# Attention scores of two heads on two halves of the partitions, two late products of GpSimd moved ahead in the delta-rule layer

## The diff under test

The score stacks hold each pair of heads on two halves of the partitions: the even head in partitions 0 to 47, the odd one in 64 to 111, the keys in both; a score matmul contracts 48 rows (51 in the attention) and not 128, and the matmuls of two heads alternate. The query stack has half its size and isn't cleared, the key stack is cleared to ones; each group is loaded by 18 transfers, not 9. In the maxima an operation for query rows from 512 on takes 512 keys (or the rest) of two heads, not all keys of one. In the attention one exponential covers two heads from kt 4 on, the first pair of scores of each kt stands ahead of the value product of the kt before (over the bounds of groups too), and TensorE's loop over groups is unrolled. In the second layer GpSimd makes kq_decayed of chunks 6 and 7 after the scaling of k at the start of the turn and not among the last chunks; the load of w_conv stands ahead of the decay rows in the queue; one convolution step of VectorE moves from the solver's last level to behind it.

```diff
...
 QROWS = HD * len(PAIRS)
-STACK_DMAS = len(PAIRS) + 3
+STACK_DMAS = 2 * (len(PAIRS) + 3)
+SIDES = (0, P // 2)
...
-            m.qst = sb0("q_stack", [P, NH, T], BF16)
+            m.qst = sb0("q_stack", [P, NH // 2, T], BF16)
...
-    sp.wait_ge(m.s_cleared, group * 2 + 2)
-    row = 0
-    for parts in (3, 2, 1):
-        sp.dma_start(m.kst[row:row + HD * parts, group, :], m.scratch_k[0:parts, keys, :]).then_inc(m.s_stack[group % 4], 16)
-        row += HD * parts
-    for r, (a, b) in enumerate(PAIRS):
-        sp.dma_start(m.qst[HD * r:HD * (r + 1), REP * group:REP * (group + 1), :],
-                     m.scratch_q[a, heads, :].rearrange("(h d) t -> d h t", d=HD)).then_inc(m.s_stack[group % 4], 16)
+    pairs = slice(REP // 2 * group, REP // 2 * (group + 1))
+    sp.wait_ge(m.s_cleared, group + 1)
+    for side, base in enumerate(SIDES):
+        row = base
+        for parts in (3, 2, 1):
+            sp.dma_start(m.kst[row:row + HD * parts, group, :], m.scratch_k[0:parts, keys, :]).then_inc(m.s_stack[group % 4], 16)
+            row += HD * parts
+        for r, (a, b) in enumerate(PAIRS):
+            sp.dma_start(m.qst[base + HD * r:base + HD * (r + 1), pairs, :],
+                         m.scratch_q[a, heads, :].rearrange("(h e d) t -> e d h t", e=2, d=HD)[side]).then_inc(m.s_stack[group % 4], 16)
 
 
 def pool_clear_stacks(g, m, group):
 
-    g.memset(m.qst[:, REP * group:REP * (group + 1), :], 0.0).then_inc(m.s_cleared, 1)
-    g.tensor_copy(m.kst[:, group, :], m.k_ones[:, 0:1].broadcast_to([P, T])).then_inc(m.s_cleared, 1)
+    g.memset(m.kst[:, group, :], 1.0).then_inc(m.s_cleared, 1)
...
                     def score(bank, at, h, qt, lo, hi, first, last=False):
-                        return pe.matmul(ps[:, bank, at:at + hi - lo], m.qst[:, REP * i + h, qt * P:(qt + 1) * P], m.kst[:, i, lo:hi],
-                                         start=first, stop=last)
-                    if op == 0:
+                        rows = slice(SIDES[h % 2], SIDES[h % 2] + QROWS)
+                        return pe.matmul(ps[:, bank, at:at + hi - lo], m.qst[rows, REP // 2 * i + h // 2, qt * P:(qt + 1) * P],
+                                         m.kst[rows, i, lo:hi], start=first, stop=last)
+                    if op < 2:
+                        keys = (op + 1) * P
                         for h in range(REP):
-                            score(b, h * P, h, 0, 0, P, h == 0)
-                        mm = pe.matmul(ps[:, b, :], m.future[:], m.identb[:].unsqueeze(1).broadcast_to([P, REP, P]), start=False, stop=True)
-                    elif op == 1:
-                        for h in range(REP):
-                            score(b + h // 2, (h % 2) * 2 * P, h, 1, 0, 2 * P, h % 2 == 0)
+                            score(b + h % 2, (h // 2) * keys, h, op, 0, keys, h // 2 == 0)
                         for q in range(2):
-                            mm = pe.matmul(ps[:, b + q, :].rearrange("p (h n) -> p h n", h=2)[:, :, P:], m.future[:],
+                            mm = pe.matmul(ps[:, b + q, 0:2 * keys].rearrange("p (h n) -> p h n", h=2)[:, :, keys - P:], m.future[:],
                                            m.identb[:].unsqueeze(1).broadcast_to([P, 2, P]), start=False, stop=True)
                     elif op < 6:
                         qt, h0 = op // 2 + 1, 2 * (op % 2)
@@ -661,11 +658,13 @@
                         for q in range(2):
                             mm = pe.matmul(ps[:, b + q, qt * P:(qt + 1) * P], m.future[:], m.identb[:], start=False, stop=True)
                     else:
-                        qt, h = divmod(op - 6, REP)
-                        qt += 4
-                        score(b, 0, h, qt, 0, HALF, True, True)
-                        score(b + 1, 0, h, qt, HALF, (qt + 1) * P, True)
-                        mm = pe.matmul(ps[:, b + 1, qt * P - HALF:(qt + 1) * P - HALF], m.future[:], m.identb[:], start=False, stop=True)
+                        qt, h0, part = (op - 6) // 4 + 4, 2 * ((op - 6) // 2 % 2), op % 2
+                        lo, hi = (HALF, (qt + 1) * P) if part else (0, HALF)
+                        for q in range(2):
+                            mm = score(b + q, 0, h0 + q, qt, lo, hi, True, not part)
+                        if part:
+                            for q in range(2):
+                                mm = pe.matmul(ps[:, b + q, qt * P - HALF:(qt + 1) * P - HALF], m.future[:], m.identb[:], start=False, stop=True)
                     mm.then_inc(s_sc, 1)
...
-                if op == 0:
-                    dst, src = m.mpart[:, 0, h0:h0 + REP], ps[:, b, :].rearrange("p (h n) -> p h n", n=P)
-                elif op == 1:
-                    dst, src = m.mpart[:, 1, h0:h0 + REP], ps[:, b:b + 2, :].rearrange("p b (h n) -> p (b h) n", h=2)
+                if op < 2:
+                    dst = m.mpart[:, op, h0:h0 + REP].rearrange("p (h e) -> p e h", e=2)
+                    src = ps[:, b:b + 2, 0:2 * (op + 1) * P].rearrange("p b (h n) -> p b h n", h=2)
                 elif op < 6:
                     qt, h = op // 2 + 1, 2 * (op % 2)
                     dst, src = m.mpart[:, qt, h0 + h:h0 + h + 2], ps[:, b:b + 2, 0:(qt + 1) * P]
                 else:
-                    qt, h = divmod(op - 6, REP)
-                    qt += 4
-                    dst, src = m.mpart[:, qt, h0 + h:h0 + h + 1], ps[:, b:b + 2, :].rearrange("p b n -> p (b n)")[:, 0:(qt + 1) * P]
+                    qt, h, part = (op - 6) // 4 + 4, 2 * ((op - 6) // 2 % 2), op % 2
+                    if part:
+                        dst, src = mlate[:, qt - 4, h0 + h:h0 + h + 2], ps[:, b:b + 2, 0:(qt + 1) * P - HALF]
+                    else:
+                        dst, src = m.mpart[:, qt, h0 + h:h0 + h + 2], ps[:, b:b + 2, :]
                 dve.wait_ge(s_sc, n + 1)
                 dve.tensor_reduce(dst, src, AX.X, ALU.max).then_inc(s_max, 1)
...
+                step.link(dve.tensor_tensor(m.mpart[:, NC // 2:, lo:hi], m.mpart[:, NC // 2:, lo:hi], mlate[:, :, lo:hi], ALU.max))
...
-        UN = NC * REP
+        UN = NC // 2 * (REP + REP // 2)
+
+        def unit(kt):
+
+            return REP * min(kt, NC // 2) + REP // 2 * max(0, kt - NC // 2)
...
+            def score(i, kt, h, bank, done, w, last):
+                rows = slice(SIDES[h % 2], SIDES[h % 2] + QROWS + 3)
+                pe.matmul(ps[:, bank, 0:w], m.kst[rows, i, kt * P:(kt + 1) * P],
+                          m.qst[rows, i * (REP // 2) + h // 2, kt * P + done:kt * P + done + w], start=True, stop=last)
+
+            def mask(bank):
+                return pe.matmul(ps[:, bank, 0:P], m.identb[:], m.future[:], start=False, stop=True)
+
+            def two_heads(i, kt, pair):
+                cols = T - kt * P
+                heads = (2 * pair, 2 * pair + 1)
+                if kt < NC // 2:
+                    n = unit(kt) + 2 * pair
+                    banks = (2 * (n % 3), 2 * ((n + 1) % 3))
+                    pe.wait_ge(s_pr, i * UN + n + 2)
+                    for done in (0, HALF):
+                        w = min(HALF, cols - done)
+                        for bank, h in zip(banks, heads):
+                            score(i, kt, h, bank + done // HALF, done, w, done > 0)
+                    for bank in banks:
+                        mask(bank).then_inc(s_sc, 1)
+                else:
+                    n = unit(kt) + pair
+                    bank = 2 * (n % 3)
+                    pe.wait_ge(s_pr, i * UN + n + 1)
+                    for q, h in enumerate(heads):
+                        score(i, kt, h, bank + q, 0, cols, False)
+                    for q in range(2):
+                        mm = mask(bank + q)
+                    mm.then_inc(s_sc, 1)
+
+            def group(i, after=True):
 
                 for kt in range(NC):
-                    cols = T - kt * P
-                    for h in range(REP):
-                        n = kt * REP + h
-                        b0 = 2 * (n % 3)
-                        pe.wait_ge(s_pr, i * UN + n + 1)
-                        done = 0
-                        while done < cols:
-                            w = min(HALF, cols - done)
-                            mm = pe.matmul(ps[:, b0 + done // HALF, 0:w], m.kst[:, bass.ds(i, 1), kt * P:(kt + 1) * P],
-                                           m.qst[:, bass.ds(i * REP + h, 1), kt * P + done:kt * P + done + w],
-                                           start=True, stop=done > 0)
-                            if done == 0:
-                                mm = pe.matmul(ps[:, b0, 0:P], m.identb[:], m.future[:], start=False, stop=True)
-                            done += w
-                        mm.then_inc(s_sc, 1)
                     if kt:
-                        pv(kt - 1)
-                pv(NC - 1)
+                        two_heads(i, kt, 0)
+                        pv(i, kt - 1)
+                    two_heads(i, kt, 1)
+                if after:
+                    two_heads(i + 1, 0, 0)
```

(106 more changed lines are left out.)

## What the kernel has to compute

```python
# first layer: 32 query heads of width 8, 8 key heads, each shared by 4 query heads
q = (x @ wq).reshape(bsz, seqlen, 32, 8).transpose(0, 2, 1, 3)
k = jnp.repeat(k, 4, axis=1); v = jnp.repeat(v, 4, axis=1)
att = jnp.einsum('bhqd,bhkd->bhqk', q, k) / math.sqrt(8)
att = jnp.where(mask[None, None, :, :], -jnp.inf, att)      # causal
att = jax.nn.softmax(att, axis=-1)
y = jnp.einsum('bhqk,bhkd->bhqd', att, v)
# second layer: gated delta rule, 16 key heads, 32 value heads of width 128
def step(S, xs):
    qt, kt, vt, gt, bt = xs
    S = S * jnp.exp(gt)[..., None, None]
    kS = jnp.einsum('bhk,bhkv->bhv', kt, S)
    S = S + bt[..., None, None] * kt[..., :, None] * (vt - kS)[..., None, :]
    return S, jnp.einsum('bhk,bhkv->bhv', qt, S)
o = o * jax.lax.rsqrt(var + 1e-06) * norm_w * _silu(z)
x = x + s * g
```

## Where the time went without the edit

| what | us |
|---|---|
| median of three runs (lowest, highest) | 1955.36 (1954.08, 1955.39) |
| the profiled execution, its span | 1955.23, 1953.5 |
| TensorE, VectorE, ScalarE, GpSimd busy in it | 1776.9, 1403.9, 992.0, 705.0 |
| score matmuls of the maxima (L645), 104 to 300 us | 68.8 busy, 276 of 339 ns |
| reductions to the maxima (L817), 104 to 300 us | 130.4 busy, idle 47.1 before them |
| one exponential (L999) over 1024, 768, 512, 384, 256, 128 columns | 1.028, 0.815, 0.602, 0.495, 0.387, 0.278 |
| one chunk of kq_decayed on GpSimd (L1840, two products) | mostly 1.42, late ones 2.40 and 3.38 |
| one pow of rsqrt_outputs on GpSimd (L1834) | 1.67 |

### Its profile

One profiled execution on the slowest core, in us unless ns is written; L12 is line 12 of the kernel. 1 busy time (PEld: TensorE's weight loads), 2 busy tenths in 40 slices (PEclk: granted clock), 3 DMA queues, 4 the chain that ended last, 5 costly groups with the idle time before them and its releaser, 6 DMA issues.

```text
span 1953.5 us, 43878 instructions
## 1 busy us (share of the span) xinstructions
PE 1776.9 (91%) x14838; PEld 1285.0 (66%) x14838; DVE 1403.9 (72%) x2477; ACT 992.0 (51%) x2744; POOL 705.0 (36%) x874
## 2 busy tenths in 40 slices
PE   4578888888699999999999999999999999999997
PEld 3247663333555578768777687687777876877776
DVE  5977773111477487887878878878888788788886
ACT  1012225777222356556556565565565665655654
POOL 5640003110220306155263362551633625516335
PEclk9899998999899999999999999999999999999999
DMA  6645672000113201010010110100101101001010
GB/s 253 221 148 184 186 204 66 25 21 1 60 38 99 93 8 44 1 43 20 23 43 0 43 43 0 43 24 20 43 0 43 43 0 43 28 15 43 0 65 21
DMA packets 76372, 112.40 MB, mean 58 GB/s; under 512 B 24332, under 2 KB 57756, under 8 KB 73122
## 3 DMA queue, kind: packets, MB, share of 16 engines
q1 hardware_dynamic: 72810, 102.95, 15.8%
q0 software_dynamic: 3072, 8.39, 1.3%
q10 hardware_dynamic: 446, 0.48, 0.1%
HBM read 86.22 MB, written 28.73 MB: 59 GB/s over the span
## 4 chain that ended last, share of the span: by engine, by line
PE 51%; POOL 7%; ACT 6%; DVE 5%; issue 4%; DMA 0%; ACTq 0%; POOLq 0%; DVEq 0%; SPq 0%
PE ps L1324 9%; PE ps L1381 4%; PE ps L1515 3%; PE ps L1618 3%; POOL kq_decayed L1840 3%; PE ps L1371 3%; PE ps L1605 3%; PE ps L1620 3%; PE ps L1589 3%; ACT gmask_Q L1760 2%; PE ps L1594 2%; PE ps L1555 2%; PE ps L1398 2%; PE ps L1408 2%; PE ps L1425 2%
## 5 line engine op out<-in xcount | busy, mean ns | idle before, releaser
L1840 POOL TENSOR_TENSOR kq_decayed<-conv,decay_rows 128x256 f32<-128x256 f32 x238 | 213.7, 921 | 459.8 <-PE ps L1618 459.8
L1968 DVE SCALAR_TENSOR_TENSOR conv<-raw,tap_st,conv 128x1024 f32<-128x1024 f32 x202 | 280.8, 1390 | 3.6
L1324 PE MATMUL ps<-xnT,w_conv_st 128*128 128x512 f32 x544 | 248.3, 600 | 0.7 <-issue 0.7
L817 DVE TENSOR_REDUCE m_part<-ps 128x1 f32<-128x640 f32 (+7 forms) x176 | 174.6, 1025 | 49.9 <-PE ps L668 38.3
L999 ACT ACTIVATE probs<-ps 128x1024 f32<-128x1024 f32 (+7 forms) x256 | 145.9, 660 | 44.5 <-PE ps L934 24.1
L1324 PEld LDWEIGHTS ps<-xnT,w_conv_st 128*128 128x128 f32 x544 | 99.0, 192 | 102.0 <-issue 97.6
L1381 PE MATMUL ps<-w_z_st,xnT 128*128 128x256 f32 x512 | 150.4, 396 | 0.0
L1639 ACT COPY raw<-ps 128x512 f32<-128x512 f32 x136 | 80.7, 593 | 126.3 <-PE ps L1324 125.6
L904 POOL DMA_INDIRECT slot_outputs<-scratch_slots_y,token_slots x32 | 30.6, 956 | 283.9 <-POOLq L497 187.8
L1371 PE MATMUL ps<-w_out_st,xn_nat 128*128 128x256 f32 x544 | 126.0, 385 | 6.7 <-ACT xn_nat L1672 6.7
L1026 DVE COPY oT<-ps 128x1024 f32<-128x1024 f32 x8 | 9.8, 1224 | 158.2 <-PE ps L921 158.2
(11 more groups left out here) (356 smaller groups left out, 4362.9 us busy)
## 6 DMA issues: line engine op xcount, KB each, us to landing
decay_rows<-scratch_egc SPq DMA_DIRECT2D x17, 1024.0 KB, 4.2
w_conv_st<-in_w_conv SPq DMA_DIRECT2D x17, 512.0 KB, 5.2
scratch_slots_x<-yacc SPq DMA_DIRECT2D x8, 1024.0 KB, 14.7
slot_rows<-scratch_slots_x SPq DMA_DIRECT2D x16, 512.0 KB, 5.2
scratch_slots_y<-slot_outputs SPq DMA_DIRECT2D x16, 512.0 KB, 3.8
w_gate_up<-in_gu SPq DMA_DIRECT2D x8, 768.0 KB, 7.9
w_gate_up<-in_gu SPq DMA_DIRECT2D x32, 192.0 KB, 3.0
k_nat_decayed<-in_gu SPq DMA_DIRECT2D x22, 256.0 KB, 2.7
```

Source lines behind the costliest of these rows:

```text
L817: dve.tensor_reduce(dst, src, AX.X, ALU.max).then_inc(s_max, 1)
L1324: mm = pe.matmul(ps[:, 6 + n % 2, :], wc[:, k, (n // 2) * P:(n // 2 + 1) * P], m.xnT[:, k, (n % 2) * HALF:(n % 2 + 1) * HALF], start=k == ...
L1840: op = g.tensor_tensor(kqe[:, e, :, at], cv[:, 0:2, at], egr[:, e, at].unsqueeze(1).broadcast_to([P, 2, P]), ALU.mult)
L1968: op = dve.scalar_tensor_tensor(out=cv[:, t, :], in0=raw[:, t, at:at + T], scalar=tap[:, t, at:at + 1], in1=cv[:, t, :], op0=ALU.mult, op1 ...
```

## Forecast, written ahead of the run

TensorE was taken to bound the changed first-layer stretches, and its waits on GpSimd's tail to cost the second layer. Gains of 25 + 15 + 19 + 1 = 60 us gave 1895 us, range 1870 to 1924.

## Measured

About level: a run takes 0.44% more time than it did.

The kernel after takes 1963.68 us (median of 17 runs, 1958.84 to 1973.92), the kernel before 1955.41 (17 runs, 1950.93 to 1960.22): 1.0044 times as long, with a 95% interval of 1.003 to 1.0058. It is slower by about 8 us, where 60 us less were forecast. The profiled execution took 1966.61 us (span 1964.5).

A forecast was written before the change was run, and what follows sets the result against it.

The forecast's parts named there:

- The second layer: 16 turns of about 78 us: nearly all 19 us of TensorE's waits for output scaling go, and 1 or 2 more.
- GpSimd's two late products: Second layer: two kq_decayed products ahead of the last gates and rsqrt leave GpSimd's tail; nearly all 19 us go.
- the moved convolution step and weight load: Second layer: the convolution step ahead of X (5.5 us) and the earlier load add 1 or 2 us of gain.
- The first layer: TensorE bounds the changed stretches; gains of 25 us in the attention and 15 in the maxima and first mixture of experts.
- 25 in the attention: Attention, 309 to 500 us: overlapped scores free up to 50 us of TensorE; about 166 us expected, 25 gained.
- 15 in the maxima with the mixture of experts: 57 to 300 us: overlapped scores give 20 to 25 us of TensorE; VectorE's floor and transfers leave 15.
- the scores of two heads overlap as the four value products do: First layer: two heads on separate partition halves overlap, freeing up to 50 us in attention, 20 to 25 before it.
- The granted clock: First layer: TensorE bounds the changed stretches at a granted clock of 0.96 to 0.99.
- The exponentials were to set the pace: Attention: ScalarE's 145.9 us of exponentials, less some 10 us for sharing, plus bubbles at value products: about 166 us.
- strongest way to the other side: Halves don't overlap, doubled key stacks load later, two moved products delay decay rows: about 1965 us; chance of slower 0.04.

## Looking back

### Why the forecast of 60 us less was wrong

**The second layer: right.** The forecast took 19 us off for GpSimd's two late products and 1 us for the moved convolution step and weight load. The stretch after the attention fell by 20.2 us in the kernel after, and with the second layer's change alone the kernel took 1932.0 us, 0.9866 times before (0.984 to 0.9893). TensorE's waits for the scaling of o, 19.1 us, are gone from the trace. The convolution step is a wash: 5.5 us of waits for X went, and 5.5 us of waits for the convolution came.

**The first layer: wrong by its sign.** The forecast was 40 us less there, 25 in the attention and 15 in the maxima with the mixture of experts. The trace has 31 us more (4.5 before the mixture of experts, 5.7 in it, 21.0 in the attention). It failed in three steps.

1. *Overlap was priced without the changes between array shapes.* The forecast reasoned that the scores of two heads overlap as the four value products do, and that this frees up to 50 us of TensorE in the attention and 20 to 25 in the maxima. The overlap is real: the attention's score matmuls went from 99.3 to 56.5 us busy. But scores now use half of the array's rows and the masks between them all, and each change costs 0.10 us at full clock (a score of 512 columns to its mask: 0.22 us over all rows, 0.32 over 51; mask to next score: 0.06 and 0.16). For two heads of 512 columns overlap saves 0.21 us and two changes take 0.2: 0.54 us after, 0.56 in the kernel whose scores went over 72 rows. By these steps, an estimate, 1024 columns gain 0.2 us, 128 columns lose 0.16, and the sixteen pairs of a group together gain some 0.6 us, not 6. With the masks moved to the half of their own head (and half of the keys on the diagonal left unmasked), and nothing else changed, the attention fell from 209.4 to 192.1 us and the kernel from 1963.7 to 1950.2 us, 0.9983 times before (0.9961 to 1.0004): of the 21.0 us lost there, the changes and the clock that goes with them were 17.3. At full clock a group takes 24.7 us with the masks over the whole array and 23.5 with them on their half, so the changes alone are about 10 of the 17 (an estimate: 1.2 us for each of eight groups) and the clock the rest. In the maxima the changes took all that overlap gave: in seven steps of the mixture of experts at full clock the scores' busy time fell from 27.2 to 18.4 us, but TensorE's as a whole rose from 69.1 to 70.5. It changed shape 101 times in them, about 10 us at 0.10 us each, an estimate.

2. *The granted clock was taken as given.* The forecast named 0.96 to 0.99 and left it there. It was 0.50 for the whole of 57 to 104 us, 0.91 from 104 to 300 and 0.93 in the attention. With the kernel before and its order untouched, and the contraction of the scores cut from 128 rows to 72 (no change of shape, no overlap, only the attention's loop unrolled), the clock was low in the same way (0.50, 0.90, 0.90) and the kernel took 1975.7 us, 20 more. That TensorE is less busy is not the reason: with one more matmul over 128 rows behind each of the first 60 operations of the maxima it was busy 47 of 47 us, at 0.50. In the kernel after the attention's groups take 24.7 us where the clock is full and 25.9 to 27.1 where it dips: against seven groups of 24.7 that is 8.4 us. The first group, begun at 0.50, is the slowest (28 us from the first exponential to its copy, 23 before). But rows are not the whole of it: with the masks, too, over half of the array, the attention's clock was 0.97, higher than with whole masks (0.93).

3. *The exponentials were to set the pace, at about 166 us.* They keep ScalarE busy for 144 to 145 us, 1 to 2 less than before and not 10 less: one of 1024 columns takes 1.03 us against 1.20 for twice one of 512 by their means, but four of 512 in a row took 2.07 us before, since they overlap at their ends. And even where neither the changes at the masks nor the clock weigh (masks on their own half, full clock) a group takes 23.5 us, against 23.65 before and some 18 of exponentials. Of each kt only one pair of scores stands ahead of the value product; ScalarE waits 0.8 us behind it each time and TensorE 0.9 us for ScalarE. The order of before, with the scores of all four heads of a kt ahead of the value product, is no cure: with the stacks of the new kernel it took 1977.8 us, since it changes shape twice per head. This step is the largest part of the miss in the attention: 46 us lie between the 25 less of the forecast and the 21 more measured, the changes at the masks and the clock with them are 17, and the other 29 stay with the masks moved.

The forecast's own strongest way to the other side ended at about 1965 us, and 1963.7 was measured. That is luck: its ground was that the halves don't overlap, and they do.

**Main cause.** The first layer's scores over half of the array lengthened it by 31 us, and the second layer's gain hid 20 of them. Of the attention's 21, 17 go back to the changes between half and whole array at 0.10 us each and the clock with them. Of the 10 us before it, the 4.5 before the first tanh shrink to 1.0 with the masks on their own half, at the same clock of 0.50 and with the same 18 transfers per group: there it is mostly the changes at the masks, made at the low clock, and not the doubled transfers. The 5.7 in the mixture of experts lie in the steps in which the clock dips: the third took 18.6 us at 0.82 against 16.8 at 0.90, the eleventh 15.9 at 0.78 against 12.3 at 1.00, while seven at full clock took 2.0 us less together. That the clock can cost as much by itself the 72 rows show, which moved the first exponential from 310.8 to 323.3 us without any change of shape.

**What stays open.** What sets the clock is not shown beyond these runs: neither why fewer rows keep it low before the mixture of experts, nor why 128 rows in the added matmuls didn't raise it by 104 us, nor why it is higher in the attention with the masks on half. A kernel with masks split into both halves, which would keep the whole result and the single shape among scores and masks, wasn't tried.

### What to carry to other kernels

Before packing small contractions into parts of the array, count how often the shape changes: here each change cost 0.10 us, nearly half of a bf16 matmul of 512 columns at full clock (0.22 us), so a pair of 512 columns between two whole-array matmuls gained next to nothing. Keep neighbours (here the masks) in the same shape. Then read the granted clock of the stretch in a run with the smaller matmuls alone, and look which engine waits for which once the matmuls are shorter: TensorE time off a loop that two engines walk by turns is not time off the kernel.

### What the runs showed of the hardware that was not expected

- A matmul over 72 rows and one over 128 of the same columns take the same time from start to start (0.22 to 0.23 us for 512), yet the clock granted from 57 to 104 us was 0.50 with the first and 0.96 with the second.
- TensorE busy 47 of 47 us by the records, and a clock of 0.50 all the while.
- With scores over 51 rows the attention's clock was 0.93 with masks over 128 rows and 0.97 with masks over 64.
- A change between 48 or 51 rows and 128 costs 0.10 us in either direction; between 72 and 128 rows none. It is the same at the matmuls of the experts: from one over all rows and 96 columns of weights to the next score 0.11 us before, 0.21 after.
